# First attention: the row maxima dealt to TensorE's schedule one head at a time, with a model of each half's time

### What does this kernel compute?

```python
qkv = layernorm(x) @ w_attn + b_attn
scores = jnp.einsum('bhqd,bhkd->bhqk', q, k) * 8 ** -0.5
# key before the query: -inf; key after it: -log(distance + 1)
scores = scores + _power_law_mask(S, scores.dtype)[None, None]
attn = jax.nn.softmax(scores, axis=-1)
out = jnp.einsum('bhqk,bhkd->bhqd', attn, v)
x = x + out @ w_proj + b_proj
```

### What was edited?

The unit of dealing is one head of a piece where it was a piece of two heads; matmul and maximum of the two heads of a piece may now stand in different halves. The cost of a half and of a maximum that the dealing goes by is computed by two new functions in place of two formulas. Everything else, the windows, the banks and the arithmetic, stays. The function moved below shares(), since it reads BY_POOL.

```diff
@@ -331,25 +331,6 @@
 
     FIRST_OF = {1: 4}
 
-    def pieces_at():
-        at = {}
-        for u in range(1, UNITS):
-            first, end = window(u)
-            span = [2 * width(h // 2 % NG) + 300 for h in range(first, end)]
-            cost = [2 * piece_width(n) + 150 for n in range(NP)]
-            cost = cost[FIRST_OF[u]:] if u in FIRST_OF else cost
-            n = spent = gone = 0
-            for h, t in zip(range(first, end), span):
-                gone += t
-                while n < len(cost) and (spent + cost[n] / 2) * sum(span) <= gone * sum(cost):
-                    at.setdefault(h, []).append((u, n + NP - len(cost)))
-                    spent += cost[n]
-                    n += 1
-            assert n == len(cost)
-        return at
-
-    PIECES_AT = pieces_at()
-
     def diagonal(n):
         qc, kt = GROUPS[n]
         return kt // TPC == qc
@@ -375,13 +356,51 @@
         return by_pool
 
     BY_POOL = shares()
+    def time_of_half(h):
+
+        n = h // 2 % NG
+        k = width(n)
+        t = 2 * (20 + 0.42 * k)
+        if h not in BY_POOL:
+            t += 100 + 4 * 0.46 * k
+        elif diagonal(n):
+            t += 200
+        if h % 2:
+            t += 200 + 1.65 * width((h // 2 - LAG) % NG)
+
+        if any((h - 2 * LAG - 4) % HALVES == 2 * m for m in LAST):
+            t -= 500
+        return t
+
+    def time_of_piece(n):
+
+        return 50 + 1.15 * piece_width(n) if PIECES[n][0] == "far" else 140 + 1.05 * piece_width(n)
+
+    def pieces_at():
+        at = {}
+        for u in range(1, UNITS):
+            first, end = window(u)
+            jobs = [(n, e) for n in range(FIRST_OF.get(u, 0), NP) for e in range(2)]
+            span = [time_of_half(h) for h in range(first, end)]
+            cost = [time_of_piece(n) for n, _ in jobs]
+            k = spent = gone = 0
+            for h, t in zip(range(first, end), span):
+                gone += t
+                while k < len(jobs) and (spent + cost[k] / 2) * sum(span) <= gone * sum(cost):
+                    at.setdefault(h, []).append((u, jobs[k]))
+                    spent += cost[k]
+                    k += 1
+            assert k == len(jobs)
+        return at
+
+    PIECES_AT = pieces_at()
     POOL_COUNT = list(itertools.accumulate(h in BY_POOL for h in range(UNITS * HALVES)))
 
     def schedule():
 
-        yield from (("max", 0, n) for n in range(NP))
+        yield from (("max", 0, (n, e)) for n in range(NP) for e in range(2))
         yield from ((what, 0, 0) for what in ("split", "turn_max", "take_max"))
-        yield from (("max", 1, n) for n in range(FIRST_OF[1]))
+        yield from (("max", 1, (n, e)) for n in range(FIRST_OF[1]) for e in range(2))
         due = {}
         for u in range(UNITS):
             for n in range(NG):
@@ -566,20 +585,19 @@
                 pe.wait_ge(*FREED[job])
             return BANK[job]
 
-        def scores_by_query(u, n):
-
+        def scores_by_query(u, at):
+            n, e = at
             kind, i, pair = PIECES[n]
             k = u * NP + n
-            if n == 0:
+            if n == 0 and e == 0:
                 pe.wait_ge(stack_in[u % BUFS], STACK * (u // BUFS + 1))
             wd = piece_width(n)
             first = S - wd if kind == "far" else i * P
-            for e in range(2):
-                rows = slice(HALF * e, HALF * e + STACKED)
-                if 2 * k + e >= MAX_BANKS:
-                    pe.wait_ge(max_set, 2 * k + e - MAX_BANKS + 1)
-                nc.tensor.matmul(m.ps[:, (2 * k + e) % MAX_BANKS, 0:wd], qs[rows, u % BUFS, pair, i * P:(i + 1) * P],
-                                      ks[rows, u % BUFS, pair, first:first + wd], start=True, stop=True).then_inc(a_mm, 1)
+            rows = slice(HALF * e, HALF * e + STACKED)
+            if 2 * k + e >= MAX_BANKS:
+                pe.wait_ge(max_set, 2 * k + e - MAX_BANKS + 1)
+            nc.tensor.matmul(m.ps[:, (2 * k + e) % MAX_BANKS, 0:wd], qs[rows, u % BUFS, pair, i * P:(i + 1) * P],
+                             ks[rows, u % BUFS, pair, first:first + wd], start=True, stop=True).then_inc(a_mm, 1)
 
         def turn_maxima(u, _):
             pe.wait_ge(nparts_set, u + 1)
@@ -784,21 +802,21 @@
         dve.wait_ge(m.ln_xnT, norm.value(NC - 1))
         nc.vector.memset(m.ps[:, 7, :], 0.0).then_inc(cleared, 1)
 
-        def maximum(u, n):
+        def maximum(u, at):
+            n, e = at
             kind, i, pair = PIECES[n]
             k = u * NP + n
             wd = piece_width(n)
-            for e in range(2):
-                h, scores = 2 * pair + e, m.ps[:, (2 * k + e) % MAX_BANKS, 0:wd]
-                dve.wait_ge(a_mm, 2 * k + e + 1)
-                if kind == "far":
-                    nc.vector.tensor_reduce(negrest[:, h, i:i + 1], scores, AX.X, ALU.max, negate=True).then_inc(max_set, 1)
-                    continue
-                if i < TPC:
-                    dve.wait_ge(max_set, 2 * (u * NP + NTH["far", i, pair]) + e + 1)
-                nc.vector.tensor_tensor_reduce(out=scores, in0=scores, in1=before[:, 0:wd], scale=-1.0,
-                                               scalar=negrest[:, h, i:i + 1] if i < TPC else 3e38, op0=ALU.add, op1=ALU.min,
-                                               accum_out=negmax[:, u % 2, h, i:i + 1]).then_inc(max_set, 1)
+            h, scores = 2 * pair + e, m.ps[:, (2 * k + e) % MAX_BANKS, 0:wd]
+            dve.wait_ge(a_mm, 2 * k + e + 1)
+            if kind == "far":
+                nc.vector.tensor_reduce(negrest[:, h, i:i + 1], scores, AX.X, ALU.max, negate=True).then_inc(max_set, 1)
+                return
+            if i < TPC:
+                dve.wait_ge(max_set, 2 * (u * NP + NTH["far", i, pair]) + e + 1)
+            nc.vector.tensor_tensor_reduce(out=scores, in0=scores, in1=before[:, 0:wd], scale=-1.0,
+                                           scalar=negrest[:, h, i:i + 1] if i < TPC else 3e38, op0=ALU.add, op1=ALU.min,
+                                           accum_out=negmax[:, u % 2, h, i:i + 1]).then_inc(max_set, 1)
 
         def split_maxima(u, _):
             dve.wait_ge(max_set, 2 * NP * (u + 1))
```

### What does the profiler show before the change?

The page is one execution under the profiler, slowest core; times in us unless marked ns, Lnnn a source line. Parts: engine busy times, 40 slices in busy tenths (PEclk is TensorE's granted clock), DMA queues, the critical chain, the costliest instruction groups (busy, mean ns, idle before and its releaser), DMA issues. The chain is left out here.

```text
span 1063.5 us, 18106 instructions
## 1 busy us (share of the span) xinstructions
PE 903.7 (85%) x6388; PEld 611.2 (57%) x6388; DVE 634.2 (60%) x1768; ACT 464.8 (44%) x1119; POOL 521.0 (49%) x504
## 2 busy tenths in 40 slices
PE   5689999999999988577997999986999984599982
PEld 3123334333334466544666889975876674589982
DVE  6986677686873456775886567782006475433323
ACT  5144565565666644253114757764442311132220
POOL 3655878877898823641223445554100011266651
PEclk9558899899999999776999899997999996699996
DMA  6800110110000000010000000302000000377764
GB/s 203 236 2 2 31 31 3 30 32 22 11 2 2 1 16 8 16 41 1 1 2 1 21 11 20 137 2 80 1 1 2 1 21 20 124 216 214 211 196 126
DMA packets 38751, 55.78 MB, mean 52 GB/s; under 512 B 7066, under 2 KB 26146, under 8 KB 38534
## 3 DMA queue, kind: packets, MB, share of 16 engines
q1 hardware_dynamic: 36154, 49.50, 15.5%
q0 software_dynamic: 2496, 5.12, 1.7%
q10 hardware_dynamic: 12, 0.01, 0.0%
HBM read 43.47 MB, written 10.94 MB: 51 GB/s over the span
## 5 line engine op out<-in xcount | busy, mean ns | idle before, releaser
L515 POOL TENSOR_TENSOR arena<-arena 128x1024 f32<-128x1024 f32 (+3 forms) x100 | 195.6, 1990 | 42.8 <-ACT arena L714 42.8
L799 DVE CUSTOM_DVE_ANT_0 ps<-ps,arena 128x512 f32<-128x512 f32 (+3 forms) x256 | 148.8, 640 | 51.4 <-PE ps L581 50.7
L714 ACT ACTIVATE arena<-ps 128x512 f32<-128x512 f32 (+3 forms) x320 | 137.8, 490 | 91.5 <-PE ps L612 62.4
L581 PE MATMUL ps<-arena 48*128 48x512 bf16 (+3 forms) x384 | 105.5, 374 | 25.1 <-DVE arena L799 13.8
L156 POOL TENSOR_SCALAR vareps<-meanvar 128x4 f32<-128x4 f32 x32 | 8.2, 257 | 173.1 <-DVE meanvar L103 171.8
L581 PEld LDWEIGHTS ps<-arena 48*128 48x128 bf16 x384 | 28.4, 95 | 93.2 <-DVE arena L799 51.9
L2280 PE MATMUL ps<-arena 128*128 128x128 f32 x624 | 79.6, 283 | 0.0
L2280 PEld LDWEIGHTS ps<-arena 128*128 128x128 f32 x624 | 76.1, 199 | 0.0
L604 PE MATMUL ps<-arena 51*128 51x512 bf16 (+3 forms) x384 | 75.1, 350 | 0.6 <-ACT arena L727 0.2
L633 PE MATMUL ps<-arena 128*9 128x512 f32 (+3 forms) x640 | 67.2, 496 | 0.6 <-POOL arena L515 0.4
L795 DVE TENSOR_REDUCE arena<-ps 128x1 f32<-128x512 f32 (+3 forms) x128 | 55.8, 484 | 18.6 <-PE ps L581 18.0
(11 more groups left out here) (349 smaller groups left out, 2074.4 us busy)
## 6 DMA issues: line engine op xcount, KB each, us to landing
arena<-in_L_ffn_w SPq DMA_DIRECT2D x39, 512.0 KB, 3.8
arena<-scratch SPq DMA_DIRECT2D x32, 192.0 KB, 4.0
arena<-in_L_ffn_w SPq DMA_DIRECT2D x16, 256.0 KB, 3.2
scratch<-arena SPq DMA_DIRECT2D x12, 256.0 KB, 3.0
arena<-expert_rows SPq DMA_DIRECT2D x8, 256.0 KB, 4.9
scratch<-arena SPq DMA_DIRECT2D x4, 384.0 KB, 3.2
scratch<-arena SPq DMA_DIRECT2D x12, 128.0 KB, 2.9
x<-in_x SPq DMA_DIRECT2D x4, 256.0 KB, 4.1
```

What stands on the lines that cost most here:

```text
L515: nc.gpsimd.tensor_tensor(e, e, weight[:, at:at + k].unsqueeze(1).broadcast_to([P, 2, k]), ALU.mult).then_inc(weighed, 1)
L581: nc.tensor.matmul(m.ps[:, (2 * k + e) % MAX_BANKS, 0:wd], qs[rows, u % BUFS, pair, i * P:(i + 1) * P], ks[rows, u % BUFS, pair, first:fir ...
L714: nc.scalar.activation(probs(g)[:, 2 * p + e, 0:wd], m.ps[:, BANK[h, e], 0:wd], ACT.Exp, scale=SCALE).then_inc(exps, 1)
L799: nc.vector.tensor_tensor_reduce(out=scores, in0=scores, in1=before[:, 0:wd], scale=-1.0, scalar=negrest[:, h, i:i + 1] if i < TPC else 3e ...
```

### What were the times without the change?

| what | value |
|---|---|
| median of 3 runs (lowest to highest) | 1056.44 us (1056.39 to 1063.86) |
| the profiled execution's own time | 1065.37 us |
| its span | 1063.5 us |
| TensorE matmul busy | 903.7 us (85%) |
| VectorE busy | 634.2 us (60%) |
| ScalarE busy | 464.8 us (44%) |
| GpSimd busy | 521.0 us (49%) |
| maxima with mask (L799), x256 instructions | 148.8 us busy, 51.4 us idle before |
| scores by query (L581 matmul), x384 | 105.5 us busy, 25.1 us idle before |

### Faster or slower?

Slower: a run takes 1.8% more time than it did.

The kernel with the change took 1074.44 us, the median of 10 runs (1068.21 to 1084.02), against 1057.51 us for the kernel before beside it. The ratio is 1.0183, with a 95% interval of 1.0137 to 1.0229: slower by almost 2%, where 1049.5 us had been predicted. The ratios here are of fast runs alone, those within 1.5% of the fastest of the same kernel, while medians and mean clocks are of all runs, one of 1974.16 us of the kernel before among them. The mean granted clock of the change was 0.897, and in 41 later runs of the kernel before it was 0.897 too, so a lower clock does not explain the loss.

A forecast was written before the change was run, and what follows sets the result against it. TensorE was taken as nearest to a bound. Gains of 5.5 and 3.7 us, taken as 9, less 2 given back, made 1056.4 - 7 = 1049.4 us; predicted 1049.5 us, between 1040 and 1058.

The forecast's parts named there:

- What bounds the stage: From 100 to 350 us: TensorE nearest to a bound, 233.82 of 250.00 us busy, with three banks for scores awaiting a maximum.
- the eight units: From 100 to 350 us: eight head groups were said to pass, 8 units of 12 making 96 products with V.
- VectorE should empty its banks meanwhile: Halves with the product with V and log matmuls: more heads go there, VectorE emptying banks during that work; no separate size.
- The 5.5 + 3.7 us to be won back: TensorE's waits for maxima, 100 to 350 us: half of the matmuls' 10.9 us, about a tenth of the weight loads' 36.7.
- The way to a longer time: Three heads gathering ahead of a product with V: 8 products 0.7 us late, about 6 us, 1062 us; slower by over 1%: 0.08.

### Why was the prediction wrong?

The main cause of the loss: the new model credits the time of the product with V to the odd half it stands in, so 237 of 328 heads were dealt to odd halves, those that end with such a product (180 before), and up to six to one half; but in TensorE's order the heads of a half stand ahead of that product. TensorE asks for four and more scores in a row with three banks, stops for VectorE, and the product and the next scores by key come late. Three edits that lessen the gathering, or its effect, each in another way bring the ratio to the kernel before from 1.0183 (1.0137 to 1.0229) to about 1.01: the old formulas with single heads (1065.86 us, 1.0080), the product's time shared by both halves (1068.93 us, 1.0095), and the same dealing with all but two heads of an odd half moved behind the product (1070.53 us, 1.0102). The new model with pairs as before keeps the loss (1074.51 us, 1.0171). None of the three brings all of it back; a second wait, told last in this list, stays in each of them.

- **What bounds the stage: right.** The prediction took TensorE for the nearest thing to a bound and VectorE's three banks for what stops it. With the change, too, the longest wait of the matmuls and of the weight loads is for VectorE's maxima (11.2 and 26.5 us from 100 to 350 us). The stretch holds fewer than the eight units that the prediction put in it, since the scores by key of all eight run from 64.4 to 367.2 us; nothing in its sum rests on that.
- **"VectorE should empty its banks meanwhile": the step that failed.** The prediction read that heads go into halves with a long product and took the product's time for time in which the banks empty. The order of jobs in the code says otherwise: scores by key with their logs, then heads, then the product. Of the time credited to a half, the part before its heads passes with VectorE idle (0.56 us in one such half) and the part behind them comes too late. That half, without a head before, went from 1.72 to 3.49 us with four. VectorE's queue and TensorE's matmuls both go in order, as the Trainium skill says (PSUM — Partial Sum Buffer, section "Engine vs sequencer instructions"); the trace agrees, the product starting 0.26 us after the head that had waited 0.75 us.
- **The 5.5 + 3.7 us to be won back: not won.** The prediction took 5.5 us off the matmuls' own wait for maxima and 3.7 us off that of the weight loads. The first was 10.9 us from 100 to 350 us and became 14.5 us: wrong in sign. The second fell from 36.7 to 33.2 us, about the size forecast, but in a stretch that now holds less of the work (1645 matmuls, 1696 before), and no time was won by it. A gain does exist: of the 24 halves of a unit, counted from 0, halves 2 and 3, which gave heads away, became shorter by 0.73 and 0.79 us (means over the halves that ran at the full clock before and after). It is outweighed by halves 11, 13 and 19, with more heads, at +0.85, +0.61 and +1.36 us, and by half 15 at +0.57 us.
- **The way to a longer time: the right mechanism, mis-sized.** The prediction named the gathering ahead of the product as its strongest rival, and priced it at a twelfth of the products, 8 of them, each 0.7 us late: 6 us, with 1062 us as the end. In fact it is three of the twelve products of nearly every unit, those of halves 11, 13 and 19, at 0.61 to 1.36 us each: 2.8 us a unit, 17 us over six, before the gains are taken off. What it said would follow is there too: GpSimd's wait for the exponentials grew from 41.8 to 52.3 us from 100 to 350 us. Its own end of 1062 us lay above the stated range, which stopped at 1058, and slower by over 1% had been given 0.08.
- **A wait the prediction did not see.** With single heads one head of the next unit lands in half 14, ahead of VectorE's split of the finished maxima. The split then began 1.9 us after the last maximum (under 0.1 us before the change), and the weight load of the turning waited for it 7.8 us from 60 to 345 us where it had been 1.5 us. Putting the split first gave back some 2 us in the trace, but its effect on the time can't be told from nothing (1.0153 against 1.0183, the intervals overlapping). With heads moved behind the product the split is later still, and TensorE's matmuls wait 10.8 us for it.

What stays open: how the last 0.8% divides that single heads under the old formulas still cost. Their trace shows the late split (7.0 us of weight load wait), half 19, empty before, now with two heads and longer by 0.54 us, half 4 with four heads for two (+1.40 us, of which half 5 gives 0.64 back) and half 9 with three for two (+0.65 us); none was taken away from that kernel alone. With heads behind the product and the split ahead of the next unit's head together the kernel is still slower by 0.6% (1067.88 us, 1.0063, 1.0024 to 1.0101), with 8.9 us of the matmuls' waits for the split. And the clock: the two kernels with heads behind the product ran at a mean of 0.889 and 0.890, and the time they would have at 0.897 (1060 and 1063 us) is only an estimate.

### What carries over to other kernels?

When work is dealt into the gaps of an in-order queue, the credit must go to the place where the gap is: time that the queue spends behind the inserted jobs of a slot helps the next slot, not this one. Where more jobs stand in a row than there are buffers, the queue stops for the drain of one (0.75 us here, at the fourth of four heads with three banks), and an average that fits (VectorE was 70% busy) says nothing of it. Finer grains slip across boundaries that coarse ones respected, so look at what now stands ahead of the job that ends a phase.

### What did the runs show of the hardware?

The granted clock moved the time as much as the edits did. The same kernel before took 1049.15 us in a run at 0.908 and 1062.57 us in one at 0.893. And the clock went with the schedule: 12 runs of the kernel with heads behind the product and the split put first had a mean of 0.889, the 17 of before beside them 0.896. At the full clock the halves of that kernel were shorter than those of before by some 5 us in sum, and yet it was slower.

Its trace shows where the clock fell. Three stops of TensorE for the split, of 2.11, 2.17 and 2.87 us, were each followed within 0.5 us by 10.2 us at the lower level (1.2 GHz); one of 1.41 us was not. With the heads behind the product alone, too, the clock was down by 2 us after each of four such stops, of 1.66 to 2.32 us. That the stops bring the clock down was not tested by itself, and they are not the only thing that does: the kernel before fell to the lower level five times between 60 and 345 us without one stop of its matmuls of over 1 us. The Trainium skill tells of a kernel whose short idle times between groups of matmuls that cycle through PSUM make the clock swing (TensorE: Matmul & The Clock Gate, section "A second HAM failure mode: psum-queue depth-cycling"). The runs here do not bear out that the short waits for a bank did it: the change, with 18.3 us of them, ran at a mean of 0.897, and the two kernels with 5.9 and 6.3 us of them at 0.890 and 0.889.
